# The first unit of a two-layer graph kernel: left projections first, linear weights turned by VectorE, two means moved

## What was changed

The left weights of layer 0 come in three chunks, ahead of the others, and TensorE starts with the left projections (samples 0 and 1 for each chunk, then samples 2 and 3), not with the values. The linear weights of layer 0 are loaded in blocks and turned by VectorE, as those of layer 1 were; their nine transposes on TensorE go, and with them fillers around them. In unit 0 the order of projections, values and splits is new. The second layer's left and right weights are fetched from ScalarE's queue. The means of layer 1's linear weights and the centring of its bias move from unit 0 to unit 1 on ScalarE.

```diff
-        x_bank = [ps_n[2], ps_c, ps_n[1]]
-        wlin_bank = ps_u + [ps_n[0]]
+        x_bank = [ps_v[0], ps_c, ps_v[1]]
...
+        def part_of(k, o):
+            return divmod(o, 2) if k else (o % KC, o // KC)
+        def right_split(d):
+            return KC + 1 + d if d < 2 else 3 * KC
...
             load_first_x(0)
-            load_w(0)
+            for c in range(KC):
+                load_first_left(c)
             load_first_x(1)
-            load_w(1)
+            load_first_right()
+            load_wlin_blocks(0)
             load_bias(0)
-            load_w(2)
             load_x(1)
             load_adj_blocks(0)
             load_adj(0)
-            load_wlin_blocks()
+            sp.wait_ge(dve_wlo, 9)
+            load_wlin_blocks(1)
             load_bias(1)
             with nc.allow_non_contiguous_dma(reason="384 words, once"):
                 sp.dma_start(a0_col[:, :], ln_a[0].rearrange("(p c) -> p c", p=P)).then_inc(d_small, 16)
...
-            sp.wait_ge(dve_wlo, 8)
-            load_w(4)
-            sp.wait_ge(dve_wlo, 9)
-            load_w(5)
...
+                def first_left():
                     for c in range(KC):
-                        if c == 1:
+                        if c == 2:
                             for b in range(KC):
                                 x_transposes(b, 1)
                         pe.wait_ge(dve_tlo, c + 1)
                         pe.wait_ge(act_whi, c + 1)
-                        for q in range(2):
+                        for d in range(KC):
                             for part in (hT_hi, hT_lo):
-                                nc.tensor.matmul(ps_v[q][:, 0:H], part[0][:, c, q, :], wlin_hi[0][:, c, :],
+                                nc.tensor.matmul(ps_n[d][:, 0:256], w_hi[0][0][:, c, d * P:(d + 1) * P],
+                                                 part[0][:, c, 0:2, :],
                                                  start=c == 0 and part is hT_hi, stop=False)
                         pe.wait_ge(dve_wlo, c + 1)
-                        for q in range(2):
-                            last = nc.tensor.matmul(ps_v[q][:, 0:H], hT_hi[0][:, c, q, :], wlin_lo[0][:, c, :],
-                                                    start=False, stop=c == KC - 1)
-                            if c == KC - 1:
-                                last.then_inc(pe_v, 1)
+                        for d in range(KC):
+                            nc.tensor.matmul(ps_n[d][:, 0:256], w_lo[0][0][:, c, d * P:(d + 1) * P],
+                                             hT_hi[0][:, c, 0:2, :], start=False, stop=c == KC - 1)
+                    for d in range(KC):
+                        for c in range(KC):
+                            if d == 0:
+                                pe.wait_ge(dve_tlo, KC + c + 1)
+                            last = product3(ps_n[d][:, 256:512],
+                                            (w_hi[0][0][:, c, d * P:(d + 1) * P], w_lo[0][0][:, c, d * P:(d + 1) * P],
+                                             hT_hi[0][:, c, 2:4, :], hT_lo[0][:, c, 2:4, :]),
+                                            c == 0, c == KC - 1)
+                        last.then_inc(pe_n, 1)
...
-                    nc.tensor.matmul(ps_v[0][:, 0:P], um[:, 0, 0, 0, :], um[:, 0, 0, 0, :], start=True, stop=True)
-                    wlin_transposes()
-                    for _ in range(2):
-                        nc.tensor.matmul(ps_v[0][:, 0:P], ident[:, :], ident[:, :], start=True, stop=True)
+                    nc.tensor.matmul(ps_u[0][:, 0:P], um[:, 0, 0, 0, :], um[:, 0, 0, 0, :], start=True, stop=True)
...
-                    first_values()
-                    projection(0)
+                    first_left()
+                    projection(3)
+                    projection(4)
+                    values(0)
+                    values(1)
+                    projection(5)
                     values(2)
...
+            def load_second_w():
+                act.wait_ge(dve_wlo, 3 * KC)
+                nc.scalar.dma_start(c_sb[1][:, 0:KC, 0:H], w_left[1].rearrange("(p c) h -> p c h", p=P))\
+                    .then_inc(d_w[4], 16)
+                nc.scalar.dma_start(y_out[:, 0:KC, :], w_right[1].rearrange("(p c) h -> p c h", p=P))\
+                    .then_inc(d_w[5], 16)
...
-                    for c in range(KC):
-                        x_high(c, 0)
-                    for c in range(KC):
-                        wlin_hi_part(c)
+                    x_high(0, 0)
+                    first_left_high(0)
+                    x_high(1, 0)
+                    x_high(2, 0)
+                    first_left_high(1)
+                    first_left_high(2)
                     return
                 if k == 0:
-                    first_w_high(0, 0)
                     for c in range(KC):
                         x_high(c, 1)
+                    first_right_high(0)
+                    n_high(0)
+                    first_right_high(1)
+                    n_high(1)
+                    wlin_hi_part(0)
+                    n_high(2)
+                    wlin_hi_part(1)
+                    n_high(3)
+                    wlin_hi_part(2)
+                    first_right_high(2)
+                    n_high(4)
+                    load_second_w()
                     v_high(0)
-                    first_w_high(0, 1)
+                    h_next(0)
                     v_high(1)
-                    first_w_high(1, 0)
-                    first_w_high(1, 1)
-                    n_high(0)
-                    first_w_high(2, 0)
-                    first_w_high(2, 1)
+                    h_next(1)
+                    n_high(5)
+                    h_next(2)
+                    w_hi_parts(1, [c_sb[1][:, 0:KC, 0:H], y_out[:, 0:KC, :]])
+                    v_high(2)
+                    v_high(3)
...
                     if k == 1:
                         for c in range(KC):
+                            wlin1_mean(c)
+                        for c in range(KC):
                             wlin1_hi_part(c)
                     n_high(3)
                     normalize(2)
                     normalize(3)
                     n_high(4)
                     n_high(5)
+                    if k == 1:
+                        centre_bias()
...
-                if k == 0:
-                    w_hi_parts(1, [c_sb[1][:, 0:KC, 0:H], y_out[:, 0:KC, :]])
-                    for c in range(KC):
-                        wlin1_mean(c)
-                    centre_bias()
...
+            def wlin_turn(l, c):
                 if c == 0:
-                    dve.wait_ge(d_w[3], 16 * A)
+                    dve.wait_ge(d_w[3 * l], 16 * A)
                 nc.vector.transpose(wlin_chunk(c), wlin_chunk(c)).then_inc(dve_wt, 1)
...
-                    for c in range(KC):
-                        x_low(c, 0)
-                    for c in range(KC):
-                        wlin_lo_part(c)
+                    x_low(0, 0)
+                    first_left_low(0)
+                    x_low(1, 0)
+                    x_low(2, 0)
+                    first_left_low(1)
+                    first_left_low(2)
                     return
                 if k == 2:
                     dve.wait_ge(act_bias, 1)
@@ -1298,18 +1328,44 @@
                         final_apply(q, normed)
                     return
                 if k == 0:
-                    first_w_low(0, 0)
                     for c in range(KC):
                         x_low(c, 1)
+                    first_right_low(0)
+                    wlin_turn(0, 0)
+                    n_low(0)
+                    first_right_low(1)
+                    n_low(1)
+                    wlin_turn(0, 1)
+                    n_low(2)
+                    wlin_lo_part(0)
+                    wlin_turn(0, 2)
+                    wlin_lo_part(1)
+                    n_low(3)
+                    wlin_lo_part(2)
+                    first_right_low(2)
+                    n_low(4)
                     dve.wait_ge(d_bias[0], 16)
-                if before:
-                    masked(0)
+                    v_bias(0)
+                    x_turn(1, 0)
+                    v_bias(1)
+                    x_turn(1, 1)
+                    x_turn(1, 2)
+                    n_low(5)
+                    h_split(0)
+                    adj_turn()
+                    h_split(1)
+                    v_bias(2)
+                    h_split(2)
+                    v_bias(3)
+                    for c in range(KC):
+                        wlin_turn(1, c)
+                    return
...
+                if k == 0:
+                    masks()
...
-                if layer_of(k) == 0:
+                if layer_of(k) == 0 and before:
                     masks()
```

(158 more changed lines are left out.)

## The computation

```python
for l in range(L):                       # L = 2
    m_left = jnp.einsum('bsh,oh->bso', h, W_left[l])
    m_right = jnp.einsum('bsh,oh->bso', h, W_right[l])
    u_left = jnp.einsum('bih,bjh->bij', h, m_left) / temper
    u_right = jnp.einsum('bih,bjh->bij', h, m_right) / temper
    u = u_left * adj_tri + u_left * diag_mask + u_right * jnp.swapaxes(adj_tri, 1, 2)
    delta_exp_u = jnp.exp(u) * adj
    attention = delta_exp_u / (jnp.sum(delta_exp_u, axis=2, keepdims=True) + 1e-10)
    h_lin = jnp.einsum('bsh,oh->bso', h, W_lin[l]) + b_lin[l]
    ctx = jnp.matmul(attention, h_lin)
    h = jax.nn.relu(_layer_norm(ctx, ln_a[l], ln_b[l]))
x = _layernorm(x + h, axis=-1)
```

## The kernel as it stood

| what | value |
|---|---|
| time, median of 3 | 827.66 us (827.45 to 828.59) |
| profiled execution | 827.34 us, span 825.5 us |
| TensorE busy (PE) | 811.7 us, 98% |
| VectorE (DVE) | 685.9 us, 83% |
| ScalarE (ACT) | 496.3 us, 60% |
| GpSimd (POOL) | 408.0 us, 49% |
| chain that ended last | PE 98%, DMA 1% |
| mean granted clock | 0.995 |

### Profiler output for the unedited kernel

The page is one execution under the profiler, slowest core; times in us unless marked ns, Lnnn a source line. Parts: engine busy times, 40 slices in busy tenths (PEclk is TensorE's granted clock), DMA queues, the critical chain, the costliest instruction groups (busy, mean ns, idle before and its releaser), DMA issues.

```text
span 825.5 us, 13444 instructions
## 1 busy us (share of the span) xinstructions
PE 811.7 (98%) x4481; PEld 739.7 (90%) x4481; DVE 685.9 (83%) x1376; ACT 496.3 (60%) x899; POOL 408.0 (49%) x403
## 2 busy tenths in 40 slices
PE   9999999999999999999999999999999999999994
PEld 8998899998899998999988999988999989999883
DVE  6786688879888788897879888798887888978886
ACT  5665554757557475564756647575574755637567
POOL 2443464445646445474455645456464454744534
PEclk9999999999999999999999999999999999999997
DMA  8540403303242150422403233142421505123012
GB/s 231 144 104 9 81 14 77 103 21 83 78 90 90 28 129 24 91 90 49 130 11 80 90 76 104 23 83 76 91 90 29 128 23 128 40 48 119 1 39 76
DMA packets 127667, 62.35 MB, mean 76 GB/s; under 512 B 100592, under 2 KB 127344, under 8 KB 127600
## 3 DMA queue, kind: packets, MB, share of 16 engines
q1 hardware_dynamic: 127456, 61.31, 29.1%
q10 hardware_dynamic: 144, 0.20, 0.1%
HBM read 37.88 MB, written 12.58 MB: 61 GB/s over the span
## 4 chain that ended last, share of the span: by engine, by line
PE 98%; DMA 1%; ACT 0%; issue 0%; POOL 0%; POOLq 0%; SPq 0%; DVE 0%
PE ps_n L447 16%; PE ps_n L446 16%; PE ps_n L445 16%; PE ps_v L445 9%; PE ps_v L447 9%; PE ps_v L446 9%; PE ps_u L447 7%; PE ps_u L445 7%; PE ps_u L446 7%; PE ps_c L445 1%; PE ps_c L447 1%; PE ps_c L446 1%; DMA c_sb<-in_L_gnn_W_lin_dram 1%; PE ps_v L487 0%; ACT h_full L746 0%
## 5 line engine op out<-in xcount | busy, mean ns | idle before, releaser
L1473 POOL TENSOR_TENSOR v_lo<-vb,v_hi 128x384 fp32r<-128x384 f32 x127 | 132.3, 1042 | 154.4 <-ACT v_hi L716 154.4
L730 ACT ACTIVATE n_hi<-ps_n 128x512 fp32r<-128x512 f32 x192 | 114.3, 596 | 119.8 <-PE ps_n L447 119.7
L1050 DVE TENSOR_TENSOR n_lo<-ps_n,n_hi 128x512 fp32r<-128x512 f32 x192 | 131.0, 684 | 53.6 <-ACT n_hi L730 52.7
L445 PE MATMUL ps_v<-wlinT_hi,hT_hi 128*128 128x384 f32 x378 | 127.0, 336 | 0.0
L447 PE MATMUL ps_v<-wlinT_hi,hT_lo 128*128 128x384 f32 x378 | 126.8, 335 | 0.0
L446 PE MATMUL ps_v<-wlinT_lo,hT_hi 128*128 128x384 f32 x378 | 126.6, 335 | 0.0
L1486 POOL TENSOR_TENSOR std<-mv,half 128x4 f32<-128x4 f32 x31 | 38.2, 1231 | 163.2 <-DVE mv L1077 163.2
L447 PE MATMUL ps_n<-hT_hi,wL_lo 128*128 128x512 f32 x288 | 112.9, 392 | 0.0
L716 ACT ACTIVATE v_hi<-vb 128x384 fp32r<-128x384 f32 x128 | 66.6, 520 | 77.0 <-DVE vb L1037 76.7
L446 PE MATMUL ps_n<-hT_lo,wL_hi 128*128 128x512 f32 x288 | 112.6, 391 | 0.0
L447 PE MATMUL ps_n<-hT_hi,wR_lo 128*128 128x512 f32 x288 | 112.4, 390 | 0.0
(11 more groups left out here) (171 smaller groups left out, 1889.9 us busy)
## 6 DMA issues: line engine op xcount, KB each, us to landing
x_in<-in_x_dram SPq DMA_DIRECT2D x60, 192.0 KB, 4.0
out_dram<-y_out SPq DMA_DIRECT2D x15, 768.0 KB, 5.6
x_res<-in_x_dram SPq DMA_DIRECT2D x14, 768.0 KB, 5.1
h_full<-c_sb SPq DMA_DIRECT2D x224, 48.0 KB, 2.0
adjT<-in_adj_dram SPq DMA_DIRECT2D x64, 64.0 KB, 3.6
adj_in<-in_adj_dram SPq DMA_DIRECT2D x16, 256.0 KB, 2.9
x_in<-in_x_dram SPq DMA_DIRECT2D x2, 768.0 KB, 4.9
c_sb<-in_L_gnn_W_left_dram SPq DMA_DIRECT2D x2, 576.0 KB, 6.4
```

The lines of the kernel that those rows point to most:

```text
L445: nc.tensor.matmul(dst, s_hi, m_hi, start=first, stop=False)
L730: nc.scalar.activation(n_hi[:, ch, :, side, :], ps_n[o % 3][:, :].rearrange("p (q i) -> p q i", q=G), ACT.Copy).then_inc(act_nhi, 1)
L1050: nc.vector.tensor_tensor(n_lo[:, ch, :, side, :], ps_n[o % 3][:, :].rearrange("p (q i) -> p q i", q=G), n_hi[:, ch, :, side, :].bitcast(F32),
L1473: nc.gpsimd.tensor_tensor(v_lo[n % 2][:, q, 0:H], vb[:, q % 2, :], v_hi[n % 2][:, q, 0:H].bitcast(F32), ALU.subtract)\
```

## Forecast, written ahead of the run

TensorE was taken to bound the kernel everywhere but at its two ends. Minus 1.5, plus 0.25, plus 0.5, plus 1.3 made plus 0.5 us on 827.66: forecast 828.1 us, range 826.6 to 829.7.

## Measured

New time over old: 1.0015, so close to no change.

| kernel | median of the timed runs | kernel before beside it | ratio (95% interval) |
|---|---|---|---|
| changed | 829.33 us | 827.88 us | 1.0015 (1.0009 to 1.0021) |

The change makes the kernel slower by 0.15%, some 1.2 us by the ratio and 1.45 us by the medians. The profiled executions lie further apart: 829.90 us (span 828.2) after, 827.34 us (span 825.5) before. Both are single runs, and the one before is among the fastest of its kernel. So the profiles show where time goes, and the medians how much.

A forecast was written before the change was run, and what follows sets the result against it.

The forecast's parts named there:

- An earlier start of 1.5 us: Start of the kernel: TensorE's first product that counts comes near 5.8 us instead of 7.30 us, gaining 1.5 us.
- The two short waits, 0.25 us together: Kernel start: waits for the second and third chunk of the left weights give back some 0.25 us.
- 0.5 us for the first unit: Allowance of 0.5 us together for the linear weights' late third low part and the second layer's splits holding vb.
- A fear, in the same 0.5 us: Next unit: the second layer's splits may hold vb; no size of its own within the 0.5 us.
- 1.3 us for the means: Second unit: moved means and centring pass on 2.1 us, less 0.84 us slack at the last n_lo: 1.3 us wait.
- Repeat rather than add to: After the second unit's wait of about 1.3 us: later splits of h repeat it and add nothing.
- The strongest way to the other side: ScalarE takes up its lag before the scores, only the 1.5 us gain remains: 826.2 us, still within 0.2%.

The follow-up runs named there:

- the swap on VectorE: Changed kernel with the first left projection's low part (n_lo) put ahead of the first turn of the linear weights on VectorE in unit 0; 829.15 us, ratio 1.0017.

## Review

### Why the prediction was nearly right, and which of its steps failed

The prediction was 828.1 us, with a range from 826.6 to 829.7 and most of the chance on a change of under 0.2%. Measured were 829.33 us against 827.88, slower by 0.15%. The time lies in the range and the change is under 0.2%, but the forecast rise was some 0.5 us and the measured one 1.2 us by the ratio and 1.45 us by the medians. A unit is one pass of four samples through one layer; there are 32.

**The main cause of the loss is the move of the three means and the bias's centring into the second unit.** Made alone in the kernel before, that move cost 1.48 us (829.19 against 827.71). Undone alone in the changed kernel, it gave back the whole loss (827.68 against 827.71). The rest of the change is worth nothing on balance: an earlier start, paid back by linear weights that land late.

**An earlier start of 1.5 us: right in kind, 1.23 us in size between the two profiles.** The prediction put the first product near 5.8 us, and it came at 6.07 us instead of 7.30 us. ScalarE ended the first turned x at 5.32 us, not 5.0, because the transposes ahead of it came every 0.43 us and not every 0.23 us as in the profile of before. That profile is the quick one of its program; in another execution with the same start the first product stood at 7.97 us, and against that one the gain is 1.90 us. The two short waits, 0.25 us together, that the prediction expected for the second and third chunk of the left weights did not appear as gaps.

**0.5 us for the first unit: mis-sized, and this is the step that failed.** The prediction allowed it for the linear weights and the second layer's splits together. But from its first product to the start of the second unit TensorE took 2.37 us more than before in the profiles (26.27 against 23.90 us), where the sum allowed 0.75 us with the two short waits. The prediction had the third low part of the linear weights ready near 18 us, and VectorE finished it at 20.49 us. What the step left out is when the weights land: the last of their four block transfers landed at 13.9 us, VectorE stood waiting 1.42 us, and TensorE another 1.42 us behind it. With the same weights fetched by rows (in a wrong order, so as a measure only) the first turn began at 11.53 us, TensorE's wait was gone, and the time fell to 828.05 us. The late landing therefore costs about 1.3 us. Moving one low part ahead of VectorE's turn hardly helped the timed runs (829.15 us). In its profile the values waited 0.43 us for the same weights, which is less than the wait that went, so why the time did not fall stays open.

**A fear, in the same 0.5 us, that the second layer's splits would hold vb (the values with their bias) in the next unit: not in the changed kernel.** No such wait is among its waits. One of 0.26 us showed with the swap on VectorE and the means back together, and there the splits did not cause it: VectorE was late with the turns of the second layer's linear weights, which landed at 30.6 us.

**1.3 us for the means: right in mechanism, a little low.** The 2.1 us of the means less 0.84 us of slack were to give a wait of 1.3 us at the last scores, which the splits of h would repeat and not add to. The second unit grew by 1.19 us, 0.93 us of it at those scores, so that term nearly stood. But the third unit grew by 0.37 us too: VectorE's splits of h came behind the late n_lo, and the third unit's values started their second and third chunk late. Together that is 1.56 us in the profile and 1.48 us in the timed runs. "Repeat rather than add to" was the failing part.

**The strongest way to the other side, 826.2 us, in which only the earlier start remains.** The changed kernel is far from it. With the weights by rows, in their wrong order, and the means in the first unit the kernel took 826.78 us, 1.16 us below the one before. So the earlier start is worth about that much once neither loss eats it; that a kernel with the weights in the right order can have it is not shown.

### What to carry to other kernels

Where one engine is 98% busy, work moved on another engine is free only up to the slack of the next thing that the busy one takes from it: three means of 0.7 us moved into a place with 0.84 us of slack cost 1.5 us of 828. A reordering at the start of a kernel must be costed from when each transfer lands, with its shape: the same 576 KB let their first reader begin at 11.5 and 12.2 us when they came in pieces of 4,608 bytes, and at 13.1 to 14.0 us in 384-byte runs. When a swap removes a wait and the median stays, look for the same transfer behind a later wait, and don't count on one profile for a difference of 1 us.

### What the runs showed of the hardware that was not expected

TensorE's pace in the first microseconds differs between executions with the same instructions. In the profile of the kernel before, a pair of 128-column transposes at 4.21 us takes 0.39 us and the next pair starts 0.23 us later. In the kernel with only the means moved, whose start is the same program, such a pair takes 0.64 us and the next starts 0.43 us later:

```profile
4.27 0.64 PE L550 MATMUL ps_n<-ident,x_in 128*128 128x128 f32 x2
4.70 0.63 PE L550 MATMUL ps_c<-ident,x_in 128*128 128x128 f32 x2
```

The full pace came near 7 us there, and between 6.6 and 7.3 us in the profile of the changed kernel and of its five variants. In both executions the engine had been busy since 1.12 us with passes over zeros. The record of the granted clock says 1.00, the level of 2.4 GHz, in every stretch of both, so here it did not show what the durations show. The cost: the first product at 7.97 instead of 7.30 us, and the second unit at 31.69 instead of 31.20 us, 0.49 us. So about half a microsecond of the 2.7 us between the two profiles is the luck of the one before, and measured against the slower of the two starts the first unit of the change lags by 0.65 us and not by 1.14. The Trainium skill, "TensorE: Matmul & The Clock Gate", Part 1, says that the point at which the full rate comes varies between runs of one kernel. By that rule, the durations here agree.
